# A recommendation tower on one core: the last tile's top with blocks in separate banks, variance on TensorE and a late division

## The chip, the cores and the metric

The kernel runs on one core of a Trainium2 chip. The metric is the device time of one execution in microseconds. The profile is one execution; its times count from the first instruction.

## The reference

For 512 examples, 26 embedding rows of 64 numbers are gathered by `ids` and go with 256 dense features through an interaction net and a small multilayer perceptron. What matters for the change is the end, per example:

```python
Zflat = Z[:, TRIL_I, TRIL_J]              # products of all pairs of 33 tokens
out = layer_norm(Zflat @ Wl.T, gl, bl)    # 512 columns
z = out * mask                            # the first 384 are used
h = jnp.concatenate([z, r_dense_t], axis=1)
h = jnp.maximum(h @ W_top1 + b_top1, 0.0) # 512 wide
h = jnp.maximum(h @ W_top2 + b_top2, 0.0) # 256 wide
y = h @ W_top3                            # 1 per example
```

The layer norm needs the variance over all 512 columns, though only 384 of them go on. The mean is taken out of the weights beforehand, so only a division by the deviation is left at run time. All is float32.

## The kernel before

The batch is cut in `TILES` = 4 tiles of 128 examples, each in `CHUNKS` = 4 steps. GpSimd gathers rows (L288). Each step transposes rows, takes their variance, mixes tables, widens to tokens, normalises them, and multiplies tokens pairwise (`token_products`, L393) into `grams`. The top of a tile runs two tiles behind its gather, spread over the steps of the loops. Every engine has its own instruction list, in the order written; they meet at semaphores. There is no planner.

After the loop comes a tail written out by hand (TensorE L517 to L537, ScalarE L711 to L730, VectorE L946 to L957). In it `t` = 3 is the last tile and `u` = 2 the one before. Both tops run interleaved there:

- `turn_features` (L397) transposes the pair features `zp` (four transposes, L409) and the extra features `zb` (L405, L407) into PSUM; `features_out` (L626) moves them to `zt`.
- `interact` (L412) computes the 512 output columns as four blocks of 128. Each block is four matmuls (L420) and one more (L422), each 128x128 by 128x128 in float32. The profile shows one such matmul as two records.
- `interactions_out` (L632) copies all four blocks to `zc` (L635), then squares them (L637). `sum_squares` (L885) adds the four blocks on VectorE (L887). `feature_variance` (L427) sums over partitions with one matmul against ones. `feature_root` (L639) takes the root, `invert_deviation` (L890) its reciprocal.
- `top1` (L432) is 12 matmuls (L437), cut in two halves of six in the tail. `first_layer` (L894) multiplies by `z_inv` (L900), adds the dense share (L903); `relu1` (L644) makes `h1`.
- `top2` (L442) is 8 matmuls (L447), `relu2` (L649) two activations with the bias `b2`, `top3` (L452) two matmuls (L456), `outputs` (L656) moves the result row to `y_sb` (L659). SyncE stores it (L268).

`places` (L238) gives the last tile its own banks: `p_mix` for blocks and first layer, `p_rt` for variance and second layer. Tile `u` uses `p_a` and `p_b`.

Of the kernel before, what the change touches and what calls it, by code (L numbers as in the profile page):

```python
# [12 lines left out]
MAXD = 512  # L13
DIMS = 384
H1, H2 = 512, 256
# [23 lines left out]
GRAM = 2 + PROJ  # L39
DUP = PROJ // 2  # L40
ZB = 2 + (GRAM + DUP) * PROJ


def feature_pairs():
# [14 lines left out]


def dlrm_tower(nc, table, ids, first, setup_a, setup_b, w_pairs, w_dense_token, w_top1, w_top1_dense, w_top2,
               dense, w_dense, out):
# [5 lines left out]
    with ctx:  # L68
        def sb(name, shape, dt=F32):
            return ctx.enter_context(nc.sbuf_tensor(name, shape, dt))  # L70
# [63 lines left out]
        bias_row = sb("bias_row", [1, H1])  # L134
        dn = sb("dn", [P, 2, BATCH])
        wd = sb("wd", [P, 2, E])
        xt = sb("xt", [P, BATCH])
        x_sq = sb("x_sq", [P, BATCH])
        x_std = sb("x_std", [P, BATCH])
# [20 lines left out]
        z_sum = sb("z_sum", [P, P])  # L160
        z_std = sb("z_std", [P, P])
        z_inv = sb("z_inv", [P, P])
        h1_pre = sb("h1_pre", [P, HT, P])
        h1_loop = sb("h1", [P, HT, P])
        h1_last = sb("h1_last", [P, HT, P])
# [12 lines left out]
        def sems(*names):  # L178
            return [ctx.enter_context(nc.semaphore(name)) for name in names]

        ids_in, first_in, a_in, b_in, wp_in, w1_in, w1_d_in, w2_in, wd_in, dn_in = sems(
            "ids_in", "first_in", "a_in", "b_in", "wp_in", "w1_in", "w1_d_in", "w2_in", "wd_in", "dn_in")
        ones_made, dve_step, idx_made = sems("ones_made", "dve_step", "idx_made")


# [22 lines left out]
        z_inverted, h1_done, h1_scaled, h1_summed, h1_out, h2_done, h2_out, out_done, out_put, stored = sems(  # L208
            "z_inverted", "h1_done", "h1_scaled", "h1_summed", "h1_out", "h2_done", "h2_out", "out_done", "out_put",
            "stored")  # L210

        block = ctx.enter_context(nc.Block())

# [24 lines left out]
        def places(t):  # L238
# [2 lines left out]
            last = isinstance(t, int) and t == TILES - 1  # L241
            return (p_mix, p_rt, zc_last, h1_last) if last else (p_a, p_b, zc_loop, h1_loop)

        def chunk_cols(g, m):

            lo = max(FIRST_EX[g], EX * m)
            hi = min((P * g + P - 1) // N_SP, EX * m + EX - 1) + 1
            return (lo - EX * m) * PROJ, (hi - EX * m) * PROJ, lo - FIRST_EX[g], hi - FIRST_EX[g]

        @block.sync  # L250
        def _(sp):
            sp.dma_start(ids_sb[:, :, :], ids).then_inc(ids_in, 16)
            sp.dma_start(F[:, :], first).then_inc(first_in, 16)
            sp.dma_start(wd[:, :, :], w_dense).then_inc(wd_in, 16)
            sp.dma_start(dn[:, :, :], dense).then_inc(dn_in, 16)
            sp.dma_start(A[:, :], setup_a).then_inc(a_in, 16)
            sp.dma_start(w1_d[:, :, :], w_top1_dense).then_inc(w1_d_in, 16)
            sp.dma_start(B[:, :], setup_b).then_inc(b_in, 16)
            sp.dma_start(wp[:, :, :], w_pairs).then_inc(wp_in, 16)
            sp.dma_start(wx[:, :], w_dense_token).then_inc(wp_in, 16)  # L260

            sp.wait_ge(gathered[0], 32 * len(PAIRS[0]))
            for k in range(3):
                sp.dma_start(w1[:, k, :], w_top1[:, k, :]).then_inc(w1_in, 16)
            for k in range(HT // 2):
                sp.dma_start(w2[:, 2 * k:2 * k + 2, :], w_top2[:, 2 * k:2 * k + 2, :]).then_inc(w2_in, 16)
            sp.wait_ge(out_put, TILES)
            sp.dma_start(out, y_sb[:, :]).then_inc(stored, 16)  # L268
            sp.wait_ge(stored, 16)
# [25 lines left out]
        def _(pe):  # L295
# [101 lines left out]
            def turn_features(t):  # L397

                to, to_b, _, _ = places(t)
                pe.wait_ge(zb_made, t + 1)  # L400
                if isinstance(t, int) and t == 0:
                    pe.wait_ge(wf_ready, 1)
                if to is p_a:
                    free_after(pe, out_put, t)
                pe.transpose(to_b[0:EXTRA, 0:P], zb[:, 0:EXTRA], ident)  # L405

                pe.matmul(to_b[0:1, 0:P], ones[:, 0:1], xt[:, bass.ds(t * P, P)], start=True, stop=True)  # L407
                for c in range(PAIR_CHUNKS):
                    mm = pe.transpose(to[:, c * P:(c + 1) * P], zp[:, c * P:(c + 1) * P], ident)  # L409
                mm.then_inc(zt_done, 1)  # L410

            def interact(t, blocks=range(4)):  # L412

                to, _, _, _ = places(t)
                pe.wait_ge(zt_out, t + 1)
                if isinstance(t, int) and t == 0:
                    pe.wait_ge(pairs_ready, PAIR_CHUNKS)
                for o in blocks:
                    for c in range(PAIR_CHUNKS):
                        pe.matmul(to[:, o * P:(o + 1) * P], wp[:, c, o * P:(o + 1) * P], zt[:, c, :],  # L420
                                  start=(c == 0), stop=False)
                    mm = pe.matmul(to[:, o * P:(o + 1) * P], wf[:, o * P:(o + 1) * P],  # L422
                                   zt[0:EXTRA, PAIR_CHUNKS, :], start=False, stop=True)
                if 3 in blocks:
                    mm.then_inc(zc_done, 1)

            def feature_variance(t):  # L427
                _, to_b, _, _ = places(t)
                pe.wait_ge(z_summed, t + 1)
                pe.matmul(to_b[:, 0:P], ones[:, :], z_sum[:, :], start=True, stop=True).then_inc(zvar_done, 1)  # L430

            def top1(t, blocks=range(HT)):  # L432
                to, _, zc, _ = places(t)
                pe.wait_ge(zc_out, t + 1)
                for h in blocks:
                    for k in range(3):
                        mm = pe.matmul(to[:, h * P:(h + 1) * P], w1[:, k, h * P:(h + 1) * P], zc[:, k, :],  # L437
                                       start=(k == 0), stop=(k == 2))
                if HT - 1 in blocks:
                    mm.then_inc(h1_done, 1)  # L440

            def top2(t, blocks=range(H2 // P)):  # L442
# [6 lines left out]
                if H2 // P - 1 in blocks:  # L449
                    mm.then_inc(h2_done, 1)  # L450

            def top3(t):  # L452
# [70 lines left out]
            token_products(t, 3)  # L523
            interact(u, [3])
            top1(u, [0, 1])
            turn_features(t)
            feature_variance(u)
            top1(u, [2, 3])
            interact(t)
            top2(u, [0])  # L530
            top1(t, [0, 1])
            feature_variance(t)
            top1(t, [2, 3])
            top2(u, [1])
            top3(u)
            top2(t)
            top3(t)  # L537


        @block.scalar  # L540
        def _(act):
# [107 lines left out]
            def relu2(t):  # L649
# [3 lines left out]
                    i = act.activation(h2[:, o, :], to_b[:, o * P:(o + 1) * P], ACT.Relu, bias=b2[:, o:o + 1])  # L653
                i.then_inc(h2_out, 1)

            def outputs(t):  # L656
# [73 lines left out]
            outputs(t)  # L730


        @block.vector
        def _(dve):
# [159 lines left out]
            def first_layer(t):  # L894
# [8 lines left out]
                dve.tensor_tensor(h1_pre[:, :, :], h1_pre[:, :, :], h1_dense[:, :, bass.ds(t * P, P)], ALU.add)\  # L903
                    .then_inc(h1_summed, 1)

            def step(t, m, between=None):
# [135 lines left out]
```

## Time and profile before

| what | value |
|---|---|
| time, median of 3 runs | 178.14 us (177.46 to 180.04) |
| profiled execution, its span | 177.5 us |
| TensorE busy | 153.7 us, 87% |
| VectorE busy | 118.7 us, 67% |
| ScalarE busy | 89.9 us, 51% |
| GpSimd busy | 101.1 us, 57% |
| mean granted TensorE clock | 0.952 |

Busy time of TensorE is that of matmul records, whose ends are modelled. The span runs from the first to the last instruction; the last store is part of it. The last gather is issued before 135 us, and the tail that the change touches begins after that.

### The profile page before, as it was taken

What the parts mean: (1) busy time and instruction counts of PE and PEld (TensorE: products, weight loads), DVE (VectorE), ACT (ScalarE), POOL (GpSimd) and SP (SyncE); (2) the same over time, 40 slices, a digit from 0 to 9 for tenths busy, and PEclk for the clock granted to TensorE, in tenths of its full rate; (3) what the DMA queues carried; (4) which work ended last, traced back from release to release, by engine and by line L of the source; (5) the groups of instructions that cost most, each with busy time, mean ns of one, the idle gap of its engine ahead of it and who ended that gap; (6) DMA issues with size and microseconds to landing.
All of it is one profiled execution on the core that took longest, in us unless ns stands there. A gap on an engine that the chain in (4) does not pass through costs nothing.

```text
span 177.5 us, 4366 instructions
## 1 busy us (share of the span) xinstructions
PE 153.7 (87%) x1798; PEld 114.6 (65%) x1798; DVE 118.7 (67%) x224; ACT 89.9 (51%) x201; POOL 101.1 (57%) x109
## 2 busy tenths in 40 slices
PE   2499796889699958875999999999999997989984
PEld 2244360758183655745979787696978764879972
DVE  2289896456858768933248889865888986675250
ACT  3014254555554758592256467655556766333242
POOL 3777777777777777777777777777774000000000
PEclk9999999686999969995699999999999999999999
DMA  5994601011111111111111110111111000000000
GB/s 107 382 350 140 213 17 30 22 33 22 30 28 30 29 29 29 26 25 26 33 23 33 22 33 22 33 25 29 29 23 22 0 0 4 0 4 0 0 4 0
DMA packets 5265, 8.46 MB, mean 48 GB/s; under 512 B 1889, under 2 KB 2273, under 8 KB 5122
## 3 DMA queue, kind: packets, MB, share of 16 engines
q0 software_dynamic: 3328, 3.41, 9.1%
q1 hardware_dynamic: 1922, 4.83, 7.9%
q8 instruction: 11, 0.18, 0.4%
q14 instruction: 4, 0.03, 0.1%
HBM read 8.23 MB, written 0.00 MB: 46 GB/s over the span
## 4 chain that ended last, share of the span: by engine, by line
POOL 33%; PE 28%; DVE 16%; issue 14%; ACT 5%; DMA 2%; DVEq 0%; ACTq 0%
POOL rows L288 33%; PE p_a L420 5%; PE p_y L382 3%; PE p_b L447 3%; PE p_mix L372 3%; DVE y_var L851 3%; PE p_q L364 2%; DVE tok L862 2%; DVE q_var L841 2%; PE p_mix L420 2%; DVE prod L838 2%; DVE z_sum L887 2%; PE p_g L393 2%; PE p_a L437 2%; DMA rows<-in_table,idx 1%
## 5 line engine op out<-in xcount | busy, mean ns | idle before, releaser
L288 POOL DMA_INDIRECT rows<-in_table,idx x104 | 100.5, 966 | 31.7 <-issue 31.4
L382 PE MATMUL p_y<-mix,ws_g 65*128 65x512 f32 x64 | 31.9, 622 | 0.9 <-DVE tok L862 0.9
L372 PE MATMUL p_mix<-proj,rows 128*128 128x192 f32 (+4 forms) x128 | 23.8, 336 | 0.0
L851 DVE TENSOR_REDUCE y_var<-sq 128x16 f32<-128x512 f32 x32 | 20.4, 675 | 3.8 <-ACT sq L585 3.8
L558 ACT ACTIVATE mix<-p_mix 64x512 f32<-64x512 f32 x32 | 18.8, 588 | 7.1 <-PE p_mix L372 6.6
L372 PEld LDWEIGHTS p_mix<-proj,rows 128*128 128x128 f32 x128 | 22.2, 217 | 0.1
L862 DVE TENSOR_TENSOR tok<-p_y,y_inv 128x512 f32<-128x512 f32 x32 | 20.6, 685 | 1.1
L356 PEld LDWEIGHTS p_rt<-setup_a_sb,rows 128*128 128x128 f32 x52 | 6.5, 151 | 21.1 <-issue 11.0
L356 PE MATMUL p_rt<-setup_a_sb,rows 128*128 128x128 f32 x52 | 9.5, 299 | 12.0 <-DMA rows<-in_table,idx 12.0
L585 ACT ACTIVATE sq<-p_y 128x512 f32<-128x512 f32 x32 | 17.8, 589 | 1.9 <-PE p_y L382 1.9
L382 PEld LDWEIGHTS p_y<-mix,ws_g 65*128 65x128 f32 x64 | 11.2, 196 | 10.2 <-issue 7.9
L553 ACT ACTIVATE rows_t<-p_rt 128x384 f32<-128x384 f32 (+1 forms) x16 | 8.2, 514 | 15.1 <-PE p_rt L356 15.0
L364 PE MATMUL p_q<-quad,rows_t 128*128 128x128 f32 x104 | 15.8, 294 | 0.0
L838 DVE TENSOR_TENSOR prod<-p_q,rows 128x384 f32<-128x384 f32 (+1 forms) x16 | 9.3, 578 | 9.4 <-PE p_q L364 9.1
L364 PEld LDWEIGHTS p_q<-quad,rows_t 128*128 128x128 f32 x104 | 14.4, 210 | 0.5 <-issue 0.5
L857 DVE RECIPROCAL y_inv<-y_std 128x32 f32<-128x32 f32 x16 | 5.6, 352 | 13.2 <-ACT y_std L590 13.2
L420 PEld LDWEIGHTS p_a<-zt,wp 128*128 128x128 f32 x96 | 13.0, 207 | 1.8 <-issue 1.7
L420 PE MATMUL p_a<-zt,wp 128*128 128x128 f32 x96 | 14.0, 292 | 0.0
L393 PE MATMUL p_g<-tok 128*32 128x34 f32 x1024 | 13.5, 199 | 0.4 <-DVE tok L862 0.3
L393 PEld LDWEIGHTS p_g<-tok 128*32 128x32 f32 x1024 | 11.1, 109 | 3.5 <-issue 1.2
L564 ACT ACTIVATE q_std<-q_var,first_sb 128x6 f32<-128x6 f32 (+1 forms) x16 | 4.8, 299 | 16.4 <-DVE q_var L841 16.4
L570 ACT ACTIVATE grams<-p_g 128x272 f32<-128x272 f32 x16 | 10.2, 636 | 2.8 <-PE p_g L393 2.6
(142 smaller groups left out, 212.8 us busy)
## 6 DMA issues: line engine op xcount, KB each, us to landing
rows<-in_table,idx POOLq DMA_INDIRECT x104, 2.4
w<-in_w_top SPq DMA_DIRECT2D x5, 256.0 KB, 3.4
wp<-in_w_pairs SPq DMA_DIRECT2D x1, 1024.0 KB, 9.1
dn<-in_dense SPq DMA_DIRECT2D x1, 512.0 KB, 4.9
w_d<-in_w_top_dense SPq DMA_DIRECT2D x1, 512.0 KB, 6.8
setup_a_sb<-in_setup_a SPq DMA_DIRECT2D x1, 503.0 KB, 5.8
setup_b_sb<-in_setup_b SPq DMA_DIRECT2D x1, 479.0 KB, 7.6
first_sb<-in_first SPq DMA_DIRECT2D x1, 144.5 KB, 2.2
```

The lines of the kernel that those rows point to most:

```text
L288: pool.indirect_dma_start(out=rows[:, g, half, :], out_offset=None, in_=table, in_offset=bass.IndirectOffsetOnAxis(ap=idx[:, t, c:c + 1], ...
L356: mm = pe.transpose(p_rt[:, i * P:(i + 1) * P], rows[:, g, :, :].rearrange("p h d -> p (h d)"), ident)
L364: mm = pe.matmul(p_q[:, i * P:(i + 1) * P], rows_t[:, i, :], quad[:, :], start=True, stop=True)
L372: mm = pe.matmul(p_mix[:, lo:hi], rows[:, g, :, :].rearrange("p h d -> p (h d)"), proj[:, g, j0:j1, :], start=(i == 0), stop=(i == len(NEE ...
L382: pe.matmul(p_y[:, half * COLS:(half + 1) * COLS], ws_g[:, :], mix[:, half, :, :].rearrange("p b q -> p (b q)"), start=True, stop=True)\
L393: mm = pe.matmul(p_g[32 * j:32 * j + 32, s * GRAM:(s + 1) * GRAM], tok[:, m % 2, b, 2:GRAM], tok[:, m % 2, b, :], start=True, stop=True)
L420: pe.matmul(to[:, o * P:(o + 1) * P], wp[:, c, o * P:(o + 1) * P], zt[:, c, :], start=(c == 0), stop=False)
L558: act.activation(mix[0:D_SP, half, :, :].rearrange("p b q -> p (b q)"), p_mix[half * D_SP:(half + 1) * D_SP, :], ACT.Copy).then_inc(mix_ou ...
L585: act.activation(sq[:, half * COLS:(half + 1) * COLS], p_y[:, half * COLS:(half + 1) * COLS], ACT.Square, scale=float(PROJ) ** -0.5).then_ ...
L838: dve.tensor_tensor(prod[:, 0:k, :, :], p_q[:, 0:k * P].rearrange("p (g h d) -> p g h d", h=2, d=D_SP), here, ALU.mult).then_inc(prod_done, 1)
L851: dve.tensor_reduce(y_var[:, half * EX:(half + 1) * EX], sq[:, half * COLS:(half + 1) * COLS].rearrange("p (b q) -> p b q", q=PROJ), AX.X, ...
L862: dve.tensor_tensor(tok[:, m % 2, b, 2:GRAM], p_y[:, half * COLS:(half + 1) * COLS].rearrange("p (b q) -> p b q", q=PROJ), y_inv[:, b].uns ...
```

## The change

Tile 3's top gets its own functions; tile 2's are as before, but some of them move in the order.

- Transposes: `turn_last_features` puts pair chunks 0 and 1 in `p_mix`, chunks 2 and 3 in `p_q`. ScalarE copies the extras and chunks 0 and 1, VectorE copies chunks 2 and 3. On TensorE `feature_variance(u)` now stands ahead of these transposes, and on ScalarE `feature_root(u)` ahead of the copies. On VectorE the copy stands ahead of `invert_deviation(u)`.
- Blocks: each of the four blocks of tile 3 has its own bank, in the order 3, 0, 1, 2. Block 3 (needed for the variance alone) is squared from PSUM. Blocks 0, 1, 2 are copied one by one by VectorE and squared by ScalarE from `zc_last`.
- Variance: the sum over blocks is no longer made by VectorE but by four accumulating matmuls against ones.
- First layer: the 12 matmuls are ordered by input block (`last_top1(0)`, `(1)`, `(2)`), between the other work.
- Division: relu(a/s + b) = relu(a + b s)/s for a positive s. So the first layer's accumulator is not divided; the dense share is multiplied by the deviation instead, in two halves, and so is the bias of the second layer, by two matmuls of one row each (`b2_row`, a new input of 1 KB loaded by SyncE). The output row alone is multiplied by the reciprocal, on VectorE.

```diff
@@ sync
             sp.dma_start(w1_d[:, :, :], w_top1_dense).then_inc(w1_d_in, 16)
+            sp.dma_start(b2_row[:, :], bias2).then_inc(b2_in, 16)
             sp.dma_start(B[:, :], setup_b).then_inc(b_in, 16)
@@ tensor
+            def turn_last_features():
+                pe.wait_ge(zb_made, last + 1)
+                pe.transpose(p_rt[0:EXTRA, 0:P], zb[:, 0:EXTRA], ident)
+                pe.matmul(p_rt[0:1, 0:P], ones[:, 0:1], xt[:, last * P:(last + 1) * P], start=True, stop=True)\
+                    .then_inc(zt_done, 1)
+                for c in range(PAIR_CHUNKS):
+                    to = p_mix if c < 2 else p_q
+                    mm = pe.transpose(to[:, c % 2 * P:(c % 2 + 1) * P], zp[:, c * P:(c + 1) * P], ident)
+                    if c % 2:
+                        mm.then_inc(zt_done, 1)
+            def last_interact(i):
...
+                o = OUTER[i]
+                for c in range(PAIR_CHUNKS):
+                    pe.matmul(outer_bank(i), wp[:, c, o * P:(o + 1) * P], zt[:, c, :], start=(c == 0), stop=False)
...
+            def last_variance(i):
+                pe.wait_ge(ends_squared, i + 1)
+                mm = pe.matmul(p_rt[:, 0:P], ones[:, :], z_sq[:, OUTER[i], :], start=(i == 0), stop=(i == 3))
...
+            def last_top1(k, blocks=range(HT)):
+                pe.wait_ge(ends_out, k + 1)
+                for h in blocks:
+                    mm = pe.matmul(p_q[:, h * P:(h + 1) * P], w1[:, k, h * P:(h + 1) * P], zc_last[:, k, :],
+                                   start=(k == 0 and h == 0), stop=(k == 2), skip_group_check=True)
...
+            def last_top2():
+                pe.wait_ge(z_rooted, last + 1)
+                for o in range(H2 // P):
+                    pe.matmul(p_rt[:, o * P:(o + 1) * P], b2_row[:, o * P:(o + 1) * P], z_std[0:1, :],
+                              start=(o == 0), stop=False, skip_group_check=True)
+                for k in range(HT):
+                    pe.wait_ge(sums_out, k // 2 + 1)
+                    for o in range(H2 // P):
...
             top1(u, [0, 1])
-            turn_features(t)
             feature_variance(u)
+            turn_last_features()
             top1(u, [2, 3])
-            interact(t)
+            last_interact(0)
+            last_interact(1)
             top2(u, [0])
-            top1(t, [0, 1])
-            feature_variance(t)
-            top1(t, [2, 3])
+            last_interact(2)
+            last_top1(0)
+            last_variance(0)
+            last_interact(3)
             top2(u, [1])
+            last_top1(1)
+            last_variance(1)
+            last_variance(2)
+            last_top1(2, [0, 1])
+            last_variance(3)
+            last_top1(2, [2, 3])
             top3(u)
-            top2(t)
+            pe.wait_ge(b2_in, 16)
+            last_top2()
             top3(t)
@@ scalar
             interactions_out(u)
-            features_out(t)
             feature_root(u)
+            last_features_out()
+            last_squares(0)
             relu1(u)
-            interactions_out(t)
+            last_squares(1)
+            last_squares(2)
+            last_squares(3)
             feature_root(t)
             relu2(u)
-            relu1(t)
+            last_relu1()
             outputs(u)
-            relu2(t)
-            outputs(t)
+            last_relu2()
@@ vector
+            def last_first_layer():
+                at = slice(last * P, (last + 1) * P)
+                for k in range(2):
+                    h = slice(2 * k, 2 * k + 2)
+                    dve.wait_ge(z_rooted, last + 1)
+                    dve.tensor_tensor(share[:, h, :], h1_dense[:, h, at],
+                                      z_std[:, :].unsqueeze(1).broadcast_to([P, 2, P]), ALU.mult).then_inc(share_scaled, 1)
+                    dve.wait_ge(h1_done, last + 1)
+                    dve.wait_ge(share_scaled, k + 1)
+                    dve.tensor_tensor(h1_pre[:, h, :], p_q[:, 2 * k * P:2 * (k + 1) * P].rearrange("p (h b) -> p h b", h=2),
+                                      share[:, h, :], ALU.add).then_inc(sums_made, 1)
+            def last_outputs():
+                dve.reciprocal(z_inv_last[:, :], z_std[0:1, :]).then_inc(end_inverted, 1)
...
+                dve.tensor_tensor(y_sb[:, last * P:(last + 1) * P], p_mix[0:1, 0:P], z_inv_last[:, :], ALU.mult)\
+                    .then_inc(out_put, 1)
...
             sum_squares(u)
+            last_features_out()
             invert_deviation(u)
             first_layer(u)
-            sum_squares(t)
-            invert_deviation(t)
-            first_layer(t)
+            for i in (1, 2, 3):
+                last_interactions_out(i)
+            dve.wait_ge(h1_out, u + 1)
+            last_first_layer()
+            last_outputs()
```

`last_relu2` is one activation of 128x256 without a bias. `last_relu1` is two of 128x256, each behind one half of the sums.

## Rows read from the trace of the kernel before

**Rows 1.** The page: span, and busy time of each engine.
```profile
span 177.5 us, 4366 instructions
PE 153.7 (87%) x1798; PEld 114.6 (65%) x1798; DVE 118.7 (67%) x224; ACT 89.9 (51%) x201; POOL 101.1 (57%) x109
```

**Rows 2.** Chain that ended last, 165 to 177.5 us: start, length, what.
```profile
168.20 0.49 PE p_rt L430 x2
...
171.64 0.60 PE p_a L456 x4
...
175.66 0.27 ACT y_sb L659
```

**Rows 3.** Timeline of TensorE in the tail: start, length, line, records.
```profile
158.58 0.27 PE L405 MATMUL p_rt<-setup_a_sb,zb 128*66 128x128 f32 x1
...
159.10 0.66 PE L409 MATMUL p_mix<-setup_a_sb,zp 128*128 128x128 f32 x4
159.59 0.39 PE L430 MATMUL p_b<-z_sum,ones 128*128 128x128 f32 x2
159.81 1.50 PE L437 MATMUL p_a<-zc,w 128*128 128x128 f32 x12
161.15 1.06 PE L420 MATMUL p_mix<-zt,wp 128*128 128x128 f32 x8
...
162.27 1.06 PE L420 MATMUL p_mix<-zt,wp 128*128 128x128 f32 x8
...
166.51 1.56 PE L437 MATMUL p_mix<-zc_last,w 128*128 128x128 f32 x12
...
168.53 1.50 PE L437 MATMUL p_mix<-zc_last,w 128*128 128x128 f32 x12
169.87 1.06 PE L447 MATMUL p_b<-h,w 128*128 128x128 f32 x8
...
172.26 2.05 PE L447 MATMUL p_rt<-h_last,w 128*128 128x128 f32 x16
```

**Rows 4.** Timeline of VectorE and ScalarE in the tail, same columns.
```profile
158.21 1.03 DVE L887 TENSOR_REDUCE z_sum<-z_sq 128x128 f32<-128x512 f32 x1
160.83 0.95 DVE L892 RECIPROCAL z_inv<-z_std 128x128 f32<-128x128 f32 x1 [1.60 <-ACT z_std L642]
163.27 0.63 ACT L647 ACTIVATE h<-h_pre 128x512 f32<-128x512 f32 x1 [2.47 <-DVE h_pre L903]
168.73 0.37 ACT L642 ACTIVATE z_std<-p_rt,first_sb 128x128 f32<-128x128 f32 x1 [1.65 <-PE p_rt L430]
174.34 0.62 ACT L653 ACTIVATE h<-p_rt,setup_b_sb 128x128 f32<-128x128 f32 x2 [1.81 <-PE p_rt L447]
```

**Rows 5.** Groups by form, whole span: busy us, mean ns of one.
```profile
L758 DVE TENSOR_TENSOR wd<-wd,small 128x256 f32<-128x256 f32 x1 | 0.4, 425 | 0.0
L761 DVE COPY wsc<-p_rt 128x128 f32<-128x128 f32 x1 | 0.3, 283 | 0.0
...
L553 ACT ACTIVATE rows_t<-p_rt 128x384 f32<-128x384 f32 x12 | 5.8, 486 | 9.3 <-PE p_rt L356 9.3
L630 ACT ACTIVATE zt<-p_rt 66x128 f32<-66x128 f32 x1 | 0.3, 262 | 0.0
```

**Rows 6.** Timeline of TensorE in the loop, then a window of the tail (PEclk before the DMA share).
```profile
81.81 1.11 PE L356 MATMUL p_rt<-setup_a_sb,rows 128*128 128x128 f32 x4 [3.00 <-DMA rows<-in_table,idx]
84.95 1.91 PE L420 MATMUL p_a<-zt,wp 128*128 128x128 f32 x8
170.00:172.00 2.00, 1.28 (x13) 0.98 (x11) 1.46 (x3) 1.04 (x3) 0.00 (x0) 1.00 0.00 0
```

**Rows 7.** DMA view (KB, median us to landing), then the timeline at the start.
```profile
setup_b_sb<-in_setup_b SPq DMA_DIRECT2D x1, 479.0 KB, 7.6
3.54 0.46 SPq L258 DMA_DIRECT2D setup_b_sb<-in_setup_b  x1
13.27 0.16 DVE L797 TENSOR_TENSOR small<-setup_b_sb 128x4 f32<-128x4 f32 x1
```

More of the change, by code:

```diff
@@ L41 @@
 ZB = 2 + (GRAM + DUP) * PROJ
+OUTER = [3, 0, 1, 2]
 def feature_pairs():
@@ L61, in dlrm_tower @@
 def dlrm_tower(nc, table, ids, first, setup_a, setup_b, w_pairs, w_dense_token, w_top1, w_top1_dense, w_top2,
-               dense, w_dense, out):
+               dense, w_dense, bias2, out):
     F32, I32 = mybir.dt.float32, mybir.dt.int32
@@ L136, in dlrm_tower @@
         wd = sb("wd", [P, 2, E])
+        b2_row = sb("b2_row", [1, H2])
         xt = sb("xt", [P, BATCH])
@@ L162, in dlrm_tower @@
         z_inv = sb("z_inv", [P, P])
+        z_inv_last = sb("z_inv_last", [1, P])
+        share = sb("share", [P, HT, P])
         h1_pre = sb("h1_pre", [P, HT, P])
@@ L179, in sems @@
             return [ctx.enter_context(nc.semaphore(name)) for name in names]
-        ids_in, first_in, a_in, b_in, wp_in, w1_in, w1_d_in, w2_in, wd_in, dn_in = sems(
-            "ids_in", "first_in", "a_in", "b_in", "wp_in", "w1_in", "w1_d_in", "w2_in", "wd_in", "dn_in")
+        ids_in, first_in, a_in, b_in, wp_in, w1_in, w1_d_in, w2_in, wd_in, dn_in, b2_in = sems(
+            "ids_in", "first_in", "a_in", "b_in", "wp_in", "w1_in", "w1_d_in", "w2_in", "wd_in", "dn_in", "b2_in")
         ones_made, dve_step, idx_made = sems("ones_made", "dve_step", "idx_made")
@@ L210, in dlrm_tower @@
             "stored")
+        ends_in, ends_done, ends_out, ends_squared, share_scaled, terms_done, sums_made, sums_out, end_inverted = sems(
+            "ends_in", "ends_done", "ends_out", "ends_squared", "share_scaled", "terms_done", "sums_made", "sums_out",
+            "end_inverted")
         block = ctx.enter_context(nc.Block())
@@ L242, in places, with outer_bank @@
             return (p_mix, p_rt, zc_last, h1_last) if last else (p_a, p_b, zc_loop, h1_loop)
+        def outer_bank(i):
+            return (p_y[:, 0:P], p_y[:, 512:512 + P], p_g[:, 0:P], p_mix[:, 0:P])[i]
         def chunk_cols(g, m):
@@ L450, in top2 @@
                     mm.then_inc(h2_done, 1)
+            last = TILES - 1
+            def turn_last_features():
[8 more added lines that the diff above has]
+                        mm.then_inc(zt_done, 1)
@@ new lines, in last_interact @@
+            def last_interact(i):
+                if i == 0:
+                    pe.wait_ge(zt_out, last + 2)
+                    pe.wait_ge(ends_in, 1)
+                o = OUTER[i]
+                for c in range(PAIR_CHUNKS):
+                    pe.matmul(outer_bank(i), wp[:, c, o * P:(o + 1) * P], zt[:, c, :], start=(c == 0), stop=False)
+                pe.matmul(outer_bank(i), wf[:, o * P:(o + 1) * P], zt[0:EXTRA, PAIR_CHUNKS, :],
+                          start=False, stop=True).then_inc(ends_done, 1)
@@ new lines, in last_variance @@
+            def last_variance(i):
+                pe.wait_ge(ends_squared, i + 1)
+                mm = pe.matmul(p_rt[:, 0:P], ones[:, :], z_sq[:, OUTER[i], :], start=(i == 0), stop=(i == 3))
+                if i == 3:
+                    mm.then_inc(zvar_done, 1)
+            def last_top1(k, blocks=range(HT)):
[3 more added lines that the diff above has]
+                                   start=(k == 0 and h == 0), stop=(k == 2), skip_group_check=True)
+                if k == 2 and HT - 1 in blocks:
+                    mm.then_inc(h1_done, 1)
@@ new lines, in last_top2 @@
+            def last_top2():
[6 more added lines that the diff above has]
+                    for o in range(H2 // P):
+                        mm = pe.matmul(p_rt[:, o * P:(o + 1) * P], w2[:, k, o * P:(o + 1) * P], h1_last[:, k, :],
+                                       start=False, stop=(k == HT - 1), skip_group_check=True)
+                mm.then_inc(h2_done, 1)
@@ L654, in relu2, with last_features_out, last_squares, last_relu1 @@
                 i.then_inc(h2_out, 1)
+            last = TILES - 1
+            def last_features_out():
+                act.wait_ge(zt_done, last + 1)
+                act.activation(zt[0:EXTRA, PAIR_CHUNKS, :], p_rt[0:EXTRA, 0:P], ACT.Copy).then_inc(zt_out, 1)
+                act.wait_ge(zt_done, last + 2)
+                act.activation(zt[:, 0:2, :], p_mix[:, 0:2 * P], ACT.Copy).then_inc(zt_out, 1)
+            def last_squares(i):
+                if i == 0:
+                    act.wait_ge(ends_done, 1)
+                    act.activation(z_sq[:, OUTER[0], :], outer_bank(0), ACT.Square, scale=float(MAXD) ** -0.5)\
+                        .then_inc(ends_squared, 1)
+                else:
+                    act.wait_ge(ends_out, i)
+                    act.activation(z_sq[:, OUTER[i], :], zc_last[:, OUTER[i], :], ACT.Square, scale=float(MAXD) ** -0.5)\
+                        .then_inc(ends_squared, 1)
+            def last_relu1():
+                for k in range(2):
+                    act.wait_ge(sums_made, k + 1)
+                    act.activation(h1_last[:, 2 * k:2 * k + 2, :], h1_pre[:, 2 * k:2 * k + 2, :], ACT.Relu)\
+                        .then_inc(sums_out, 1)
+            def last_relu2():
+                act.wait_ge(h2_done, last + 1)
+                act.activation(h2[:, :, :], p_rt[:, 0:H2].rearrange("p (o b) -> p o b", b=P), ACT.Relu).then_inc(h2_out, 1)
             def outputs(t):
@@ L904, in first_layer, with last_features_out, last_interactions_out @@
                     .then_inc(h1_summed, 1)
+            last = TILES - 1
+            def last_features_out():
+                dve.wait_ge(zt_done, last + 3)
+                dve.tensor_copy(zt[:, 2:4, :], p_q[:, 0:2 * P].rearrange("p (c b) -> p c b", b=P)).then_inc(ends_in, 1)
+            def last_interactions_out(i):
+                dve.wait_ge(ends_done, i + 1)
+                dve.tensor_copy(zc_last[:, OUTER[i], :], outer_bank(i)).then_inc(ends_out, 1)
+            def last_first_layer():
+                at = slice(last * P, (last + 1) * P)
+                for k in range(2):
+                    h = slice(2 * k, 2 * k + 2)
[8 more added lines that the diff above has]
+                dve.reciprocal(z_inv_last[:, :], z_std[0:1, :]).then_inc(end_inverted, 1)
+                dve.wait_ge(out_done, last + 1)
+                dve.wait_ge(end_inverted, 1)
+                dve.tensor_tensor(y_sb[:, last * P:(last + 1) * P], p_mix[0:1, 0:P], z_inv_last[:, :], ALU.mult)\
+                    .then_inc(out_put, 1)
             def step(t, m, between=None):
@@ L1029 @@
               "w_dense_token": w_dense_token, "w_top1": w1, "w_top1_dense": w1_dense, "w_top2": w2,
-              "dense": dense, "w_dense": w_dense}
+              "dense": dense, "w_dense": w_dense,
+              "bias2": np.asarray(x["b_top2"], np.float32).reshape(1, H2)}
     arrays = {f"in_{k}": np.ascontiguousarray(v) for k, v in arrays.items()}
```

## The prediction

> **What bounds the kernel now.** I read the page first: TensorE is busy for 87% of a span of 177.5 us [rows 1]. Then the chain that ended last, then the timelines of the tail, engine by engine. The reader is to see in the chain that its last 10 us run through TensorE's list and, where TensorE waits, through ScalarE and VectorE [rows 2]. The timeline of TensorE then shows how much of the tail is work and how much is waiting. Only that part changes, so everything up to 158.58 us stays as it is: that is where the transposes of the last tile began [rows 3].
>
> I use one measure: the place at which the next matmul starts. Six matmuls take 159.81 to 161.15, so 1.34 us, or 0.223 each; a block of five takes 161.15 to 162.27, so 1.12; the seven transposing records take 158.58 to 159.59, so 1.01 [rows 3]. A wait adds about 0.11 for the first weight load: the variance matmul at 168.20 was followed by the next at 168.53, not 0.22 but 0.33 later [rows 2, 3].
>
> From 158.58 to the place behind the last matmul of `top2(t)` (172.26 + 0.11 + 8 x 0.223 = 174.15) the old tail needs 15.57 us. Its work is: transposes 1.01, blocks 4.46, and in single matmuls 1 + 6 for tile 2, 8 `top2(u)`, 12 `top1(t)`, 1 variance, 2 `top3(u)`, 8 `top2(t)`, together 38 x 0.223 = 8.49. That is 13.96. The rest, about 1.6, are three waits: for `z_sum` (the place was 166.51 + 1.34 = 167.85, the next after the variance 168.53, so 0.46), for `relu2(u)` (169.87 + 0.89 = 170.76; `top3(u)` starts at 171.64 with 0.11 of loading, 0.99) and for `h1_last` (0.17) [rows 2, 3]. So TensorE fills about nine tenths of this tail already, and what the change can win by shorter chains is at most 1.6 us.
>
> **The change part by part.**
>
> *More work on TensorE.* The variance takes four matmuls in place of one, the bias of the second layer two of one row. That is 5 x 0.223 = 1.12 us, all in TensorE's list, on the path. The order of blocks and the separate banks change no count. The price of a one-row weight matmul I take as that of any other, 0.223; the bound below is 0 if they fill a wait, which is 0.45 less.
>
> *The variance of tile 2 moved ahead of the transposes.* `z_sum(u)` ends at 158.21 + 1.03 = 159.24 [rows 4]. Before, the transposes lay over that; now TensorE stands at 158.58 with nothing else in its list. It starts at 159.30, and the next place is 159.63. That is 1.05 for a matmul of 0.22, so a new wait of 0.83 us. Queued behind it: transposes, rest of `top1(u)`, all blocks. Its cover was exactly the thing that moved. Places then: transposes end 160.64, `top1(u)` 161.98.
>
> *Copies of the features.* The transposes' results are there at 159.63 + 1.18 = 160.81 (1.18 from 158.58 to the end of the record at 159.10, 0.66 long) [rows 3]. VectorE copies 128x256 from PSUM. No row has that form; bounds are 0.28 (one copy of 128x128) and 0.57 (two of them); I take 0.42, that of the 128x256 operation in SBUF, as the nearest in size [rows 5]. So 161.27, before 161.98: hidden. But `z_inv(u)` is queued behind it on VectorE. It starts 161.29; from there to the start of `relu1(u)` are 2.44 us (160.83 to 163.27), and that takes 0.63 [rows 4]. So `h1(u)` is ready at 164.36 and the `top2(u)` half, whose place is 161.98 + 2.23 = 164.22, waits 0.14 and 0.11 of loading, and with semaphores 0.28. By the bounds of the copy, 0.14 to 0.43. With this wait places are: `top2(u,[0])` 165.39, block 1 166.51, `last_top1(0)` 167.40, variance 167.62, last block 168.74, `top2(u,[1])` 169.63, `last_top1(1)` 170.52, two variances 170.97, two `last_top1(2)` matmuls 171.42, last variance 171.64, two more 172.09.
>
> *Copies and squares of blocks.* Three copies of 0.28 on VectorE and four squares of 0.26 to 0.37 on ScalarE [rows 4, 5]. The last block is complete at 168.9, its copy at about 169.2, its square at 169.6; they are used at 170.97 and 171.42. Hidden by `top2(u,[1])` and `last_top1(1)`; without this cover they would cost 0.3 each. Gone with them are the 0.60 copy, the 0.63 square, `z_sum` and `z_inv` of tile 3. They lay on the old path only through its waits, which are counted.
>
> *Root and ReLU in ScalarE's list.* This is the second cost. `relu2(u)` has had its input since 169.8, but stands behind `feature_root(t)`, which waits for the last variance: 171.81 (0.39 from the start of such a matmul) [rows 3]. Root 171.84 to 172.21 (0.37), then `relu2(u)` until 172.72 (0.62 for two, the first overlapping the root by 0.1) [rows 4]. So `top3(u)`, whose place is 172.09, starts at 172.78, and with loading that is a wait of 0.80. The old wait there was 0.99. Place after `top3(u)` 173.33, after the two bias matmuls 173.78.
>
> *First layer in halves.* VectorE: product 0.42, sum 0.42, twice, from 172.25 [rows 5]: sums at 173.09 and 173.95, their ReLUs (0.38 for 128x256, between 0.26 and 0.49 [rows 5]) at 173.5 and 174.35. They are used at 173.78 and 174.67. Hidden behind `relu2(u)`, `top3(u)` and the bias, with some 0.3 to spare. `top2(t)` ends at 173.78 + 16 x 0.111 = 175.56.
>
> *The end.* Before: last place 174.15, `y_sb` ended 175.66 + 0.27 = 175.93, so 1.78 [rows 2]. Now `relu2(t)` is one activation of 0.38 in place of 0.62 [rows 4], minus 0.24 (0.13 to 0.36 by the bounds of 0.26 and 0.49), and the product on VectorE takes 0.28 in place of 0.27. The reciprocal of 0.95 runs from 173.97 to 174.92, under `top2(t)`. So 1.55, and the result row is there at 177.1.
>
> *The new load.* SyncE spends some 0.46 us per issue, so B lands 0.46 later: 3.54 + 7.6 + 0.46 = 11.6; VectorE first uses it at 13.27 [rows 7]. Hidden with 1.7 to spare; the gathers are on another queue.
>
> Sum: + 1.12 work, + 0.83 and + 0.28 and + 0.80 new waits, - 1.62 old waits, - 0.23 at the end = **+1.18 us**. The profiled execution would go from 177.5 to 178.7; its span lies 0.6 below the median shown, so on the median's footing it is 179.3, 0.7% more.
>
> **The rivals.**
>
> *A, the waits are won.* The change does shorten the chain from the last block to the first layer (copy, square, reduction 1.03, reciprocal 0.95). If the three new waits were covered, the sum would be 1.12 - 1.62 - 0.23 = -0.73, so 177.4 us. For it: each block's copy and square lie under other matmuls. Against it: two of the three waits follow from the order of the lists alone, and `z_sum(u)` cannot be earlier. Shown by TensorE going on right behind 158.58.
>
> *B, the added work hides, the waits stay as large as the old.* Four of five added matmuls would have to stand where TensorE would wait anyway: 178.14 + 1.18 - 4 x 0.223 = 178.4. The two bias matmuls do stand ahead of a possible wait; if ReLU and sums are later than I say, they cost nothing but something else does.
>
> *C, the clock falls: slower.* In the loop TensorE waited 3.00 us before 81.81, and eight records then took 1.91 us where they take 1.06 at full clock [rows 3, 6], that is 1.2 for 2.4 GHz. Here the place would be the new wait at 158.6, 0.7 us long, or the one at 172.1; it decides if one of them brings the clock down. Price: eight records cost 0.85 more, so each 3 us at half clock lose about 1.3; 3 to 6 us at half clock give 180.7 to 182.0. Against it: between 170 and 172 TensorE was busy only 1.28 of 2.00 us, and the granted clock stayed 1.00 [rows 6]. The Trainium skill (TensorE: Matmul & The Clock Gate, section What's actually happening) says that the slow level is the default and that activity releases it; by that rule each added wait speaks against this change, and if it bit here the time would be this rival's, against 179.3 by the row. That the loop's long wait was followed by slow matmuls agrees with it. One chance in ten, since the old tail stood waits of nearly a microsecond at full clock.
>
> *D, the new load matters.* If B came more than 1.7 us later, VectorE's setup would move by the excess; the tiles after it wait for gathers anyway. Price of a full microsecond: 180.3.
>
> **How the numbers follow.** The forecast 0.70, A 0.10, B 0.07, C 0.10, D 0.03. The forecast's own range is the sum with the bounds: copy -0.14 to +0.15, ReLU -0.12 to +0.11, bias -0.45 to 0, and some 0.3 either way for the spread of medians: 178.5 to 180.0. To hold 8 in 10 the range reaches to B and into C and takes in part of the spread that the three runs before show: 178.0 to 181.0. About 2% is what a measurement of this kernel can tell from no change, here 3.6 us. A gain of that size is twice all the waits of the tail: 0.02. A loss of that size (over 181.7) needs C at its long end or D with it: 0.05. The rest, 0.93, lies within.
>
> **What would show it.** Right: TensorE idle for 0.7 us from 158.5, released by `z_sum`; idle again for 0.7 us before the `p_a` matmuls of `top3(u)`, released by `relu2(u)`, with `z_std` just ahead of it; a short wait before the first `top2(u)` half; clock 1.00 in the tail; the store issued 1.2 us later than before. Wrong: a granted clock of 0.5 behind 160 (C); no idleness at 158.5 (A); matmuls of the tail at more than 0.223 each, or copies and ReLUs of 128x256 much longer than 0.42 and 0.38, so that `top2(t)` waits too; or a different time ahead of 158.5, where nothing was meant to change.

## The result, and the profile after

| | before | after |
|---|---|---|
| median of 20 runs | 179.23 us | 180.54 us |
| ratio, 95% interval | | 1.0103 (1.0080 to 1.0126) |
| span of the profiled execution | 177.5 us | 178.7 us |
| from the last tile's VectorE transpose to the end of its `y_sb` | 20.07 us | 21.48 us |

By the ratio the changed kernel is 1.0% slower, and the interval is clear of zero. The ratio is taken from fast runs alone, while the two medians are of all 20 runs each: they are 1.31 us or 0.73% apart. The median of the kernel before was 178.14 us over 3 runs and is 179.23 over 20; the forecast of 179.3 was put on the lower footing. In difference it was + 0.7%.

The last line of the table is what the change did. Its start is the first operation of the tail that both kernels have in common (155.86 us before). I call that stretch the tail from here on. The page of the changed kernel:

```profile
span 178.7 us, 4399 instructions
PE 151.4 (85%) x1808; PEld 112.0 (63%) x1808; DVE 119.5 (67%) x230; ACT 89.3 (50%) x202; POOL 101.8 (57%) x109
```

TensorE's busy time fell by 2.3 us against [rows 1], though it has more to do. In the tail alone it rose from 17.50 to 18.93 us; ahead of the tail, where no list changed, it fell from 136.16 to 132.44. That fall goes with the granted clock of the whole execution, 0.981 on average here and 0.952 before; it is full in the tail of both. So the page says nothing of the tail. The timeline of TensorE in the tail does (start, length, line, records, and in brackets the idle time before it and who ended it):

```profile
156.90 1.60 PE L450 MATMUL p_a<-zc,w 128*128 128x128 f32 x12 [0.69 <-ACT zc L711]
159.05 0.49 PE L443 MATMUL p_b<-z_sum,ones 128*128 128x128 f32 x2 [0.55 <-DVE z_sum L993]
159.37 0.27 PE L470 MATMUL p_rt<-setup_a_sb,zb 128*66 128x128 f32 x1
...
160.38 1.50 PE L450 MATMUL p_a<-zc,w 128*128 128x128 f32 x12
161.72 1.06 PE L486 MATMUL p_y<-zt,wp 128*128 128x128 f32 x8
...
163.73 0.39 PE L487 MATMUL p_y<-zt,wf 66*128 66x128 f32 x2
164.11 1.16 PE L460 MATMUL p_b<-h,w 128*128 128x128 f32 x8
165.10 1.06 PE L486 MATMUL p_g<-zt,wp 128*128 128x128 f32 x8
...
171.13 0.39 PE L493 MATMUL p_rt<-z_sq,ones 128*128 128x128 f32 x2
171.35 0.61 PE L501 MATMUL p_q<-zc_last,w 128*128 128x128 f32 x4
172.50 0.60 PE L523 MATMUL p_a<-h,setup_b_sb 128*1 128x128 f32 x4 [0.53 <-ACT h L729]
173.02 0.71 PE L510 MATMUL p_rt<-z_std,b_row 1*128 1x128 f32 x4
173.66 2.05 PE L515 MATMUL p_rt<-h_last,w 128*128 128x128 f32 x16
```

The waits stand where the order of the lists puts them. The variance matmul of tile 2 (L443) stands ahead of the transposes and is released by `z_sum`. From the place where `top1(u)`'s first half ends (156.90 + 0.11 + 1.34 = 158.35) to the transposes at 159.37 it is 1.02 us, less 0.22 of work: a wait of 0.80 us. In [rows 3] the transposes began at that very place (158.58), without a wait. The `top2(u)` half waits 0.27 with its loading (163.73 + 0.22 = 163.95, first next matmul 164.11 + 0.11). `top3(u)` (L523) waits for its ReLU: the place was 171.35 + 0.45 = 171.80, it starts at 172.50 with 0.11 of loading, 0.81.

ScalarE in the same stretch:

```profile
171.56 0.37 ACT L718 ACTIVATE z_std<-p_rt,first_sb 128x128 f32<-128x128 f32 x1 [2.27 <-PE p_rt L493]
171.82 0.62 ACT L729 ACTIVATE h<-p_b,setup_b_sb 128x128 f32<-128x128 f32 x2
173.01 0.42 ACT L753 ACTIVATE h_last<-h_pre 128x256 f32<-128x256 f32 x1 [0.57 <-DVE h_pre L1034]
173.88 0.42 ACT L753 ACTIVATE h_last<-h_pre 128x256 f32<-128x256 f32 x1 [0.44 <-DVE h_pre L1034]
```

The ReLU of tile 2 (L729) had its input since about 169.5 and starts behind the root that waited 2.27 us. And VectorE, whose last line takes the place of ScalarE's `y_sb` at the chain's end in [rows 2]:

```profile
172.03 0.42 DVE L1030 TENSOR_TENSOR share<-h_dense,z_std 128x256 f32<-128x256 f32 x1 [3.08 <-ACT z_std L718]
172.56 0.42 DVE L1034 TENSOR_TENSOR h_pre<-p_q,share 128x256 f32<-128x256 f32 x1
173.76 0.93 DVE L1039 RECIPROCAL z_inv_last<-z_std 1x128 f32<-1x128 f32 x1
176.82 0.28 DVE L1042 TENSOR_TENSOR y_sb<-p_mix,z_inv_last 1x128 f32<-1x128 f32 x1 [2.13 <-PE p_mix L523]
```

The clock stayed full, behind both new waits. Windows of the tail, PEclk before the DMA share, as in [rows 6]:

```profile
157.50:160.00 2.50, 1.96 (x15) 1.34 (x15) 1.49 (x2) 0.39 (x3) 0.00 (x0) 1.00 0.00 0
160.00:162.50 2.50, 2.50 (x24) 2.50 (x24) 1.81 (x3) 0.65 (x2) 0.00 (x0) 1.00 0.00 0
...
170.00:172.50 2.50, 1.97 (x19) 1.78 (x18) 0.42 (x1) 0.89 (x3) 0.00 (x0) 1.00 0.00 0
172.50:175.00 2.50, 2.50 (x20) 2.10 (x21) 2.03 (x4) 0.99 (x3) 0.00 (x0) 1.00 0.00 0
175.00:177.50 2.50, 1.31 (x11) 0.77 (x9) 0.28 (x1) 0.38 (x1) 0.00 (x0) 1.00 0.00 0
```

So 1.41 us of tail, 0.8% of the whole, are accounted for. The medians (0.73%) ask for no more; what the ratio has beyond 0.8% is a question of the part ahead.

### The profile page after: what moved, and what is told of

It is laid out like the page before. It is cut to its first block, busy times and chain, and to the rows that moved or that the text cites. A ratio compares the mean times of both kernels' runs of the same rounds, so it can differ in the third digit from the quotient of the medians.

```text
span 178.7 us, 4399 instructions
## 1 busy us (share of the span) xinstructions
PE 151.4 (85%) x1808; PEld 112.0 (63%) x1808; DVE 119.5 (67%) x230; ACT 89.3 (50%) x202; POOL 101.8 (57%) x109
## 4 chain that ended last, share of the span: by engine, by line
POOL 47%; issue 18%; PE 16%; DVE 12%; ACT 3%; DMA 2%; DVEq 0%; ACTq 0%
POOL rows L301 47%; PE p_b L460 2%; DVE y_var L957 2%; DVE tok L968 2%; PE p_a L433 1%; DVE zb L977 1%; DMA rows<-in_table,idx 1%; DVE q_var L947 1%; PE p_q L501 1%; DVE prod L944 1%; DVE z_sum L993 1%; PE p_rt L515 1%; PE p_y L395 1%; DMA ids_sb<-in_ids 1%; PE p_y L486 1%
## 5 line engine op out<-in xcount | busy, mean ns | idle before, releaser
L395 PE MATMUL p_y<-mix,ws_g 65*128 65x512 f32 x64 | 31.3, 611 | 1.2 <-DVE tok L968 1.2
L385 PE MATMUL p_mix<-proj,rows 128*128 128x192 f32 (+4 forms) x128 | 21.9, 318 | 0.0
L385 PEld LDWEIGHTS p_mix<-proj,rows 128*128 128x128 f32 x128 | 20.4, 202 | 0.1
L377 PE MATMUL p_q<-quad,rows_t 128*128 128x128 f32 x104 | 15.1, 286 | 0.0
L377 PEld LDWEIGHTS p_q<-quad,rows_t 128*128 128x128 f32 x104 | 13.8, 202 | 0.5 <-issue 0.5
L433 PEld LDWEIGHTS p_a<-zt,wp 128*128 128x128 f32 x96 | 11.9, 191 | 1.8 <-issue 1.7
L433 PE MATMUL p_a<-zt,wp 128*128 128x128 f32 x96 | 12.9, 278 | 0.0
```

Source lines behind the costliest of these rows:

```text
L377: mm = pe.matmul(p_q[:, i * P:(i + 1) * P], rows_t[:, i, :], quad[:, :], start=True, stop=True)
L385: mm = pe.matmul(p_mix[:, lo:hi], rows[:, g, :, :].rearrange("p h d -> p (h d)"), proj[:, g, j0:j1, :], start=(i == 0), stop=(i == len(NEE ...
L395: pe.matmul(p_y[:, half * COLS:(half + 1) * COLS], ws_g[:, :], mix[:, half, :, :].rearrange("p b q -> p (b q)"), start=True, stop=True)\
```

## The experiments

Theory: the tail is longer by the work added to TensorE and by two waits that its order and ScalarE's leave open. Rivals: the waits are only where a longer chain of dependences shows; the new load, or the part ahead of the tail, costs the rest. For each run two readings count: the ratio to the kernel before on the same chip, and the tail in its trace.

**The changed kernel again.**

> The changed kernel once more, as the reference of its neighbours. Theory (two new waits and 1.12 us of added matmuls make the tail 1.2 to 1.4 us longer): 0.7 to 0.9% slower than the kernel before. Rival (the part ahead of the tail, 158 us of unchanged lists, also became slower): about 1.0% or more, and the tail begins later than before.

Ratio 1.0085 (1.0053 to 1.0117), tail 21.48 us, to the hundredth that of the first trace. The tail began at 156.42 us instead of 155.62. The ratio is the theory's, but its interval holds the rival's 1.0% too, and the later start is no more than the spread seen further down.

**Tile 2's variance behind the transposes again.**

```diff
@@ tensor
-            feature_variance(u)
             turn_last_features()
+            feature_variance(u)
@@ scalar
-            feature_root(u)
             last_features_out()
+            feature_root(u)
```

> The changed kernel with tile 2's variance matmul behind the last transposes again, and its root behind the copies. Theory: the wait for z_sum of 0.8 us is gone and all else moves ahead by it: 0.75 us less than the changed kernel, 0.2 to 0.4% slower than before. Rival (the wait only moves to the first top2(u) half, because z_inv(u) comes as late as ever): the gain is 0.2 us or less.

Ratio 1.0037 (1.0000 to 1.0074), tail 20.68 us, 0.80 less. The timeline of TensorE shows the transposes right behind `top1(u)` and no idle time in front of the variance:

```profile
157.18 1.60 PE L450 MATMUL p_a<-zc,w 128*128 128x128 f32 x12 [0.69 <-ACT zc L711]
158.62 0.27 PE L470 MATMUL p_rt<-setup_a_sb,zb 128*66 128x128 f32 x1
...
159.63 0.39 PE L443 MATMUL p_b<-z_sum,ones 128*128 128x128 f32 x2
```

The wait was cost without a return: nothing behind it needed the variance earlier.

**`relu2(u)` ahead of the last root.**

```diff
@@ scalar
-            feature_root(t)
             relu2(u)
+            feature_root(t)
             last_relu1()
```

> The changed kernel with relu2(u) ahead of the last root on ScalarE. Theory: top3(u) no longer waits (0.8 us), but half of it comes back as a wait of top2(t) for the first half of h1 (some 0.4 us): 0.3 to 0.4 us less than the changed kernel. Rival (the top3(u) wait is the whole price): 0.8 us less. Rival (the chain root, share, sum, ReLU is what bounds): no gain.

Tail 21.30 us, only 0.18 less; the ratio, 1.0105 (1.0056 to 1.0154) from 6 runs, can't show so little. More than half of what it won came back one step further on:

```profile
172.24 0.61 PE L501 MATMUL p_q<-zc_last,w 128*128 128x128 f32 x4
172.78 0.60 PE L523 MATMUL p_a<-h,setup_b_sb 128*1 128x128 f32 x4
173.30 0.71 PE L510 MATMUL p_rt<-z_std,b_row 1*128 1x128 f32 x4
173.44 0.42 DVE L1034 TENSOR_TENSOR h_pre<-p_q,share 128x256 f32<-128x256 f32 x1
...
173.89 0.42 ACT L753 ACTIVATE h_last<-h_pre 128x256 f32<-128x256 f32 x1 [1.09 <-DVE h_pre L1034]
...
174.36 1.38 PE L515 MATMUL p_rt<-h_last,w 128*128 128x128 f32 x10 [0.35 <-ACT h_last L753]
```

`top3(u)` no longer waits, but `top2(t)` waits for the first half of `h1`. I had expected 0.3 to 0.4 us. From the last first-layer matmuls to `top3(u)` it is now 0.54 us (172.24 to 172.78) where it was 1.15 (171.35 to 172.50), so 0.61 is won and not 0.8. From the bias to `top2(t)` it is 1.06 where it was 0.64, so the 0.4 expected to come back did come back: it had covered the chain root, share, sum, ReLU. The miss lies in the first number. Even without a wait, `top3(u)` starts 0.09 us and the bias behind it 0.16 us later than at 0.223 a matmul (0.54 and 0.52 against 0.45 each).

**Both.** Both edits above.

> The changed kernel with both orders mended: tile 2's variance behind the transposes, relu2(u) ahead of the last root. The tail, from the start of the last tile's VectorE transpose to the end of the last y_sb, was 21.48 us in the changed kernel, 20.68 with the first mend, 21.30 with the second, 20.07 before. Theory (the mends add up): 20.5 us, so still 0.4 longer than before, which is what the added matmuls cost beyond the waits that are gone. Rival (each wait hid part of the other): 20.2 or less.

Tail 20.50 us, ratio 1.0016 (0.9979 to 1.0054): 0.80 + 0.18 = 0.98, they add up. With the two orders mended the change is 0.43 us of tail longer than before, no longer to be told from it by timing.

**Blocks first.** The first mend, and a new order of the last tile's list; ScalarE's to match.

```diff
@@ tensor
             last_interact(0)
             last_interact(1)
-            top2(u, [0])
             last_interact(2)
-            last_top1(0)
-            last_variance(0)
             last_interact(3)
-            top2(u, [1])
+            top2(u, [0])
+            last_top1(0)
+            last_variance(0)
+            last_variance(1)
+            last_variance(2)
+            last_variance(3)
             last_top1(1)
-            last_variance(1)
-            last_variance(2)
-            last_top1(2, [0, 1])
-            last_variance(3)
-            last_top1(2, [2, 3])
-            top3(u)
+            last_top1(2)
+            top2(u, [1])
             pe.wait_ge(b2_in, 16)
             last_top2()
+            top3(u)
             top3(t)
@@ scalar
-            relu2(u)
             last_relu1()
-            outputs(u)
+            relu2(u)
             last_relu2()
+            outputs(u)
```

> The first mend, and the last tile's list on TensorE put in another order: all four blocks first, then top2(u) half, top1 block 0, four variances, the rest of top1, the other top2(u) half, bias, top2(t), and top3(u) last, with ScalarE's list to match (and an own h2 for the last tile). Same work on TensorE as the changed kernel. Theory (the change's chains are short enough, only its order leaves them open): all waits but one of about 0.3 us go, tail 19.3 to 19.6 us, 0.2 to 0.5% faster than before. Rival (the waits come from the chain root, share, sum, ReLU and move to top2(t)): 20.0 us or more.

Tail 19.29 us, ratio 0.9957 (0.9926 to 0.9987): faster than before, with all of the change's work in it. Tile 3 also got its own `h2`, since its `relu2` now stands ahead of `top3(u)`. The new waits of TensorE's list are gone; the view of waits shows for the matmuls of the tail only the one at its head, for `zc`, which the other kernels have too, and a short one at its end (us in total, times, longest):

```profile
DVE h_pre L1035 <- PE p_q L502: 0.9, 1, 0.9
...
PE p_a L451 <- ACT zc L712: 0.7, 1, 0.7
...
PEld p_mix L525 <- ACT h_last L759: 0.2, 1, 0.2
```

VectorE now waits for the last first-layer matmul, not the other way round.

**Blocks first, and the sum over blocks on VectorE.** As before, but one variance matmul in place of four, and the 1 KB load last in SyncE's list.

```diff
@@ tensor
-            last_variance(0)
-            last_variance(1)
-            last_variance(2)
-            last_variance(3)
+            feature_variance(t)
@@ vector
+            dve.wait_ge(ends_squared, 4)
+            dve.tensor_reduce(z_sum[:, :], z_sq[:, :, :].rearrange("p o b -> p b o"), AX.X, ALU.add)\
+                .then_inc(z_summed, 1)
```

> As the run with the early blocks, but the four variance matmuls are one again, behind a sum over blocks on VectorE, and the 1 KB load stands last in SyncE's list. Theory (with the blocks early, the reduction of 1.03 us lies under other matmuls, and three matmuls of 0.22 are saved): tail 18.8 to 19.1 us, 0.5 to 0.7% faster than before. Rival (the reduction is late for the variance and the wait eats the gain): no shorter than the run with the early blocks.

Tail 18.91 us, ratio 0.9936 (0.9895 to 0.9978). The reduction of 1.04 us starts at 167.00 and the variance matmul at 168.10, where its place was 167.91: a wait of 0.30 with its loading, against three matmuls saved (0.67). So "variance on TensorE" costs 0.38 us once its cover is there. The load's place has no part in this: it left the tail of the changed kernel at 21.48 us (last table below). The chain that ended last now runs through TensorE alone up to the last product on VectorE:

```profile
167.19 0.89 PE p_q L502 x8
168.08 0.02 issue
168.10 0.49 PE p_rt L444 x2
168.59 1.79 PE p_q L502 x16
170.38 0.89 PE p_b L461 x8
171.27 0.64 PE p_rt L511 x4
171.91 1.98 PE p_rt L516 x16
```

Its line L511 gave the next question: to the next matmul the four records of the bias take 0.64 where four others take 0.45.

**The bias matmuls with 128 rows.** As the run above, `b2_row` with 127 rows of zeros (128 KB, loaded last).

```diff
-        b2_row = sb("b2_row", [1, H2])
+        b2_row = sb("b2_row", [P, H2])
...
-                    pe.matmul(p_rt[...], b2_row[:, o * P:(o + 1) * P], z_std[0:1, :],
+                    pe.matmul(p_rt[...], b2_row[:, o * P:(o + 1) * P], z_std[:, :],
```

> As the run with early blocks and the sum on VectorE, but the bias matmuls have 128 rows (row 0 holds the bias, the others zeros; 128 KB loaded last) in place of one. In the traces the two one-row matmuls took some 0.74 us with what follows them, where two others take 0.45. Theory (the 0.29 comes with the one-row form): tail 18.6 to 18.7 us in place of 18.91. Rival (it comes from the waits written ahead of them, or from the next matmul's wait): tail 18.9 us.

Tail 18.53 us, 0.38 less, ratio 0.9938 (0.9900 to 0.9975). The timelines of TensorE, first with one row, then with 128:

```profile
170.21 1.06 PE L461 MATMUL p_b<-h,w 128*128 128x128 f32 x8
171.20 0.71 PE L511 MATMUL p_rt<-z_std,b_row 1*128 1x128 f32 x4
171.84 2.05 PE L516 MATMUL p_rt<-h_last,w 128*128 128x128 f32 x16
```

```profile
168.69 1.06 PE L461 MATMUL p_b<-h,w 128*128 128x128 f32 x8
169.59 0.61 PE L511 MATMUL p_rt<-z_std,b_row 128*128 128x128 f32 x4
170.03 1.95 PE L516 MATMUL p_rt<-h_last,w 128*128 128x128 f32 x16
```

From L461 to L511 it is 0.99 and then 0.90, from L511 to L516 0.64 and then 0.44, and L516 takes 2.05 and then 1.95. The waits written ahead of them are the same in both. So the form with one row costs 0.1 in front, 0.2 between and 0.1 behind. The ratio, 0.9938 against 0.9936, is too coarse to show 0.2%.

**The load, early and late.** The kernel before with nothing but the 1 KB load (and a wait for it at the end of SyncE's list), ahead of B (twice) and behind the weight loads; and the changed kernel with the load late.

```diff
@@ sync, added to the kernel before
+            sp.dma_start(b2_row[:, :], bias2).then_inc(b2_in, 16)
             sp.dma_start(B[:, :], setup_b).then_inc(b_in, 16)
```

> The kernel before with nothing but the new 1 KB load in SyncE's list, ahead of B. Theory: B lands some 0.5 us later with 1.7 us to spare: no change within 0.2%. Rival D (the load matters, and explains what the tail does not): 0.3% slower or more.

> The changed kernel with the 1 KB load behind the weight loads in SyncE's list. Theory D' (the load alone made the kernel before 0.5% slower, interval 0.24 to 0.75%, by something in the part ahead of the tail): the ratio to before falls to the 0.8% that the tail's 1.41 us make. Rival (that 0.5% was the spread of the part ahead of the tail): the ratio stays at 0.85 to 1.05%.

> The kernel before with the 1 KB load ahead of B, a second time. If the load really slows the part ahead of the tail: 0.3 to 0.6% slower than before again. Rival (spread between chips and runs): within 0.2% of before.

> The kernel before with the 1 KB load behind the weight loads. If the place ahead of B was what cost time: no change within 0.2%, and less than the run with the load ahead of B beside it. Rival (any new tensor or load shifts the part ahead of the tail): as slow as the run beside it.

| run | ratio, 95% interval | tail, us | tail begins at, us |
|---|---|---|---|
| before + load ahead of B | 1.0050 (1.0024 to 1.0075) | 20.07 | 154.93 |
| the same again | 1.0001 (0.9972 to 1.0029) | 20.07 | 157.02 |
| before + load late | 1.0006 (0.9965 to 1.0048) | 20.06 | 154.31 |
| changed kernel, load late | 1.0066 (1.0031 to 1.0100) | 21.48 | 153.98 |

The 0.5% of the first run did not come back in the second, on the same kernel. Its interval of 95% was clear of zero, and without the repeat I would have called the load a cause. Rival D's way is closed by the traces. With the load ahead of it, B is issued 0.38 us later than in [rows 7], and VectorE uses it no later; here the changed kernel:

```profile
3.91 0.34 SPq L271 DMA_DIRECT2D setup_b_sb<-in_setup_b  x1
12.34 0.16 DVE L903 TENSOR_TENSOR small<-setup_b_sb 128x4 f32<-128x4 f32 x1
```

In the eight traces with the load ahead of B this first use begins at 12.34 to 12.96 us, in the five others at 12.78 to 13.36. The changed kernel with the load late decides less: 1.0066 lies within the interval of the repeat (1.0085) but under that of the first timing (1.0080 to 1.0126), and its own interval holds the 0.8% expected if the load mattered as well as 0.85% and more, expected if not. With the load early the ratios are higher by 0.2 to 0.3% on average in both kernels, so an effect of that size by some other way is not excluded. The last column says why this is hard: the very same kernel began its tail at 154.93 and at 157.02 us, and over all runs it lies between 153.98 and 157.02, while the tail itself repeats to 0.01.

## Why the prediction was right or wrong

**The outcome as a whole: the way right, but put down as no change.** Forecast + 0.7% under a chance of 0.93 for "within 2%"; measured + 1.03% by the ratio (0.80 to 1.26%, clear of zero) and + 0.73% by the medians. The step that failed here is the sentence that 2% is what a measurement can tell from no change: 20 runs against 20 gave an interval of a quarter of a per cent to either side, and a loss of 1% stands out of it. The forecast of 179.3 also rested on a median of 3 runs that lay 1.1 us under that of 20. On the median of 20 the same sum gives 180.4 against 180.54 measured; the range of 178.0 to 181.0, put on the lower footing, held that by its width.

**The sum of the tail: + 1.18 forecast, + 1.41 measured.** Term by term:

| term | forecast | measured |
|---|---|---|
| variance, three more matmuls | 0.67 | 0.67 |
| bias, two one-row matmuls | 0.45 | 0.70 (172.50 + 0.555 = 173.05 to 173.66, and 0.10 behind them) |
| wait for `z_sum(u)` | 0.83 | 0.80 |
| wait for `h1(u)` | 0.28 | 0.27 |
| wait for `relu2(u)` | 0.80 | 0.81 |
| old waits | - 1.62 | gone |
| the end | - 0.23 | as forecast: 0.38 and 0.28 long |

The one mis-sized term is the bias, 0.45 forecast and 0.70 measured: "the price of a one-row weight matmul I take as that of any other" failed. Its bound was set from 0 up to the value itself, so the error lay on the side that I had left out. The run with 128 rows shows the cause: with all 128 rows, 0.38 us of tail came off. In that order 0.1 of it stood in front of the bias, where the changed kernel shows nothing, so its own excess is 0.25. The measured terms add up to 1.40; the tail grew by 1.41.

**The waits** came where they were forecast and from what was forecast, in order of the lists: the run with the variance moved back took off 0.80 us. For the wait of `top3(u)` the place was right, but its worth was not asked for: half of it covered the first layer's chain, and taking it away won 0.18 of 0.81.

**First layer in halves, copies, squares** were hidden, as forecast. But the halves were closer to the edge than "some 0.3 to spare": each ReLU took 0.42, not 0.38, and the sum started 0.11 behind the end of its share. The halves of `h1` were ready at 173.43 and 174.30 and used from 173.66 and 174.55, so 0.23 and 0.25 to spare. Of that 0.19 came from the bias matmuls being slower than forecast: partly it was luck that nothing waited here.

**Rival A** (the waits are won, 177.4 us) did not come true in this order. The runs with the blocks first show that it was a matter of order: the same work with a tail of 19.29 us, 0.78 under the old. **Rival B** did not occur: no added matmul stood in a wait. **Rival C** did not occur: 1.00 throughout the tail, also behind the new waits of some 0.7 us. That fits [rows 6] and says no more than that waits of this length did no harm here; the Trainium skill's rule (TensorE: Matmul & The Clock Gate, section What's actually happening) that idleness leads back to the slow level wasn't put to the test by them. **Rival D** did not occur by its own way, as VectorE used B no later; some other effect of the load is not shown: one run for it, its repeat against it.

**What stays open** is the rest between 0.8% by the tail and 1.03% by the ratio. The interval reaches down to 0.80%, the two other timings of the same tail gave 0.85% and 0.66%, and the medians of all runs are 0.73% apart. That this rest is the spread of the part ahead of the tail is the simplest reading, but it is argued, not shown.

## What to carry to other kernels

Where one engine has nine tenths of a stretch full, a change that shortens the others' chains and adds matmuls can win only what that engine waits, and loses all that is added: count its waits first, and then place the new short chains so that the long list covers them. A small operation moved ahead in an in-order list is worth asking two things: who waits for it at the new place, and what stood over its input at the old one. Here the same work made the tail 1.4 us longer in one order and 0.8 us shorter in another, and the version with the blocks first, one variance matmul and a bias of 128 rows (tail 18.53 us, ratio 0.9938) beats both kernels.

## What was not expected of the hardware

- A float32 matmul with one row of weights (1x128 by 1x128) is no cheaper than one of 128 rows, and two of them between full ones cost 0.38 us more, of which 0.2 lies between them and the next.
- Two dependent operations on VectorE of 0.42 us each, 128x256, with a semaphore between them, start 0.53 us apart.
- In front of the one-column matmuls of `top3(u)` 0.09 us stays even where they wait for nothing (172.24 to 172.78, 0.54 against 0.45).
- The tail repeats to 0.01 us from trace to trace (four of the old tail, three of the changed one), while the time at which it begins moves by 3 us, and by 2.1 us between two traces of the very same kernel. A single whole-kernel time says little of a change of 1 us; the same stretch in one trace says it at once.
